# Token sums and two reciprocal rows of a channel-attention kernel, sent through DRAM instead of TensorE

**Trace summary.** The page is one execution under the profiler, slowest core; times in us unless marked ns, Lnnn a source line. Parts: engine busy times, 40 slices in busy tenths (PEclk is TensorE's granted clock), DMA queues, the critical chain, the costliest instruction groups (busy, mean ns, idle before and its releaser), DMA issues.

```text
span 434.0 us, 7018 instructions; the slowest of 8 cores (431.7 to 434.0 us)
## 1 busy us (share of the span) xinstructions
PE 403.6 (93%) x2222; PEld 204.1 (47%) x2222; DVE 366.1 (84%) x628; ACT 287.8 (66%) x621; POOL 137.1 (32%) x150
## 2 busy tenths in 40 slices
PE   3967979999999999999999999999999999999971
PEld 0213435444445445455454545455455555665541
DVE  3888975788988989999999999999786998548886
ACT  1727896886877786877867777766767876535500
POOL 4555642221313131322223122344153444323200
PEclk9996999999999999999999999999999999999995
DMA  7608994344443444435354452777887788735405
GB/s 217 183 1 128 170 147 79 62 76 72 75 72 69 78 75 72 85 62 96 60 89 74 72 97 50 126 126 129 240 161 137 127 146 145 122 69 96 83 0 193
DMA packets 34581, 45.16 MB, mean 104 GB/s; under 512 B 15792, under 2 KB 15856, under 8 KB 34544
## 3 DMA queue, kind: packets, MB, share of 16 engines
q0 software_dynamic: 18144, 33.04, 44.7%
q1 hardware_dynamic: 16400, 11.67, 10.5%
HBM read 6.42 MB, written 2.10 MB: 20 GB/s over the span
## 4 chain that ended last, share of the span: by engine, by line
PE 62%; DVE 19%; issue 7%; ACT 5%; DMA 4%; POOL 0%; SPq 0%; DVEq 0%; ACTq 0%; POOLq 0%
PE ps L972 28%; PE ps L1004 27%; DVE cacc L763 4%; DMA store<-xt 3%; ACT e_ring L568 3%; PE ps L986 2%; DVE weight L783 2%; DVE keep L642 2%; DVE t_ring L743 2%; DVE el_ring L751 2%; PE ps L978 2%; DMA xl<-xTl 1%; DVE stats L614 1%; ACT eh_ring L564 1%; DVE store L905 1%
## 5 line engine op out<-in xcount | busy, mean ns | idle before, releaser
L452 POOL DMA_DIRECT2D zsum<-e_ring x126 | 109.2, 889 | 251.2 <-ACT e_ring L568 225.3
L743 DVE SCALAR_TENSOR_TENSOR t_ring<-ps,shift 128x512 f32<-128x512 f32 x128 | 87.9, 688 | 38.7 <-PE ps L972 28.3
L972 PE MATMUL ps<-xh 128*128 128x512 f16 (+3 forms) x288 | 105.5, 367 | 6.3 <-issue 2.5
L544 ACT ACTIVATE store<-ps,nbias 128x512 f32<-128x512 f32 x128 | 86.7, 679 | 31.4 <-DVE weight L783 28.9
L972 PE MATMUL ps<-xl,xh 128*128 128x512 f16 (+3 forms) x288 | 105.4, 367 | 0.0
L564 ACT ACTIVATE eh_ring<-t_ring 128x512 f16<-128x512 f32 x128 | 80.5, 629 | 37.4 <-DVE t_ring L743 24.9
L972 PE MATMUL ps<-xh,xl 128*128 128x512 f16 (+3 forms) x288 | 105.2, 366 | 0.0
L751 DVE TENSOR_TENSOR el_ring<-e_ring,eh_ring 128x512 f16<-128x512 f32 x128 | 90.2, 705 | 11.8 <-ACT e_ring L568 11.0
L1004 PE MATMUL ps<-el_ring,xTh 128*128 128x512 f16 x256 | 97.0, 379 | 0.0
L1004 PE MATMUL ps<-eh_ring,xTl 128*128 128x512 f16 x256 | 97.0, 379 | 0.0
L1004 PE MATMUL ps<-eh_ring,xTh 128*128 128x512 f16 x256 | 97.0, 379 | 0.0
(11 more groups left out here) (107 smaller groups left out, 278.8 us busy)
## 6 DMA issues: line engine op xcount, KB each, us to landing
zsum<-e_ring POOLq DMA_DIRECT2D x126, 256.0 KB, 3.3
store<-xt SPq DMA_DIRECT2D x8, 512.0 KB, 11.1
store<-xq SPq DMA_DIRECT2D x4, 512.0 KB, 9.9
out<-store SPq DMA_DIRECT2D x8, 256.0 KB, 2.2
xh<-xTh SPq DMA_TRANSPOSE x6, 4.0
xl<-xTl SPq DMA_TRANSPOSE x6, 3.8
w1T<-w1t SPq DMA_DIRECT2D x1, 64.0 KB, 11.6
w2T<-w2t SPq DMA_DIRECT2D x1, 64.0 KB, 11.1
```

What stands on the lines that cost most here:

```text
L452: nc.gpsimd.dma_start(zsum[:, z_copy[v], cols(tile.blk)], e_ring[:, v % E_SLOTS, :], accum_op=ALU.add).then_inc(z_added[v % E_SLOTS], 16)
L544: nc.scalar.activation(store[:, tile.o % EXP_SLOTS, :], ps[:, tile.bank, :], ACT.Exp, bias=nbias[:, n:n + 1], scale=float(2.0 ** (-2 * XS) ...
L743: nc.vector.scalar_tensor_tensor(t_ring[:, tile.v % EXPONENTS, :], ps[:, tile.bank, :], float(2.0 ** (-2 * XS)), shift[:, cols(tile.blk)], ...
L972: last = nc.tensor.matmul(wide(ps[:, slot, new:]), a[:, tile.row, k, :], channels(c, k, tile.blk * TPB + len(kept), TPB - len(kept)), star ...
```

**Starting point.**

- time, median of 3 runs: 435.48 us (435.45 to 435.87)
- the profiled execution: 435.88 us, span 434.0 us on the slowest core
- TensorE busy: 403.6 us (93%)
- VectorE busy: 366.1 us (84%)
- ScalarE busy: 287.8 us (66%)
- TensorE busy from 370 to 420 us: 10.00, 9.91, 9.40, 9.94 and 9.17 us in each 10 us
- share of 16 DMA engines from 390 to 420 us: 0.57, 0.47 and 0.15
- output store of 256 KB, issue to landing: 2.2 us

**Reference program.**

```python
def ref(x, gamma, w1, b1, w2, b2):               # x: (4, 256, 64, 64)
    x_norm = (x - mean(x, 1)) * rsqrt(var(x, 1) + 1e-5)
    x_flat = x_norm.reshape(B, C, H * W)
    correlation = einsum('bcn,bcm->bnm', x_flat, x_flat)
    attn = softmax(correlation, axis=-1)
    context = einsum('bcm,bnm->bcn', x_flat, attn).reshape(B, C, H, W)
    s = mean(context + x, axis=(2, 3))
    h = relu(s @ w1.T + b1)
    cw = sigmoid(h @ w2.T + b2)
    return x + gamma * (context * cw[:, :, None, None])
```

**Modification.** The row of token sums is written to DRAM early and read back with channels on the partitions, as two values for each channel; VectorE adds the two. For the first two own blocks (`SENT = 2`), VectorE only takes the reciprocal; one DMA writes it to DRAM as a row of 512, a second one broadcasts the row to all partitions, into `zsum`'s second copy, which has been read by then. The first two normalisations take their factor from there and stand one tile later in VectorE's order. The last two blocks still go over TensorE, and `gather_sums` waits for the reciprocal before it and no longer for the normalised context.

```diff
@@ -155,6 +155,7 @@
 
 
     Z_LATE = 2
+    SENT = 2
     z_copy, z_prior, newest = {}, {}, {}
     for tile in by_v:
         if tile.v >= len(by_v) - Z_LATE:
@@ -236,6 +237,10 @@
         rz_wide = sb("rz_wide", [P, 2, TPB, P], F16)
         w_pair = sb("w_pair", [P, NT, 2], F16)
         x_row = sb("x_row", [1, CH, C], F32)
+        x_part = sb("x_part", [P, CH, CH], F32)
+        rz_first = sb("rz_first", [P, SENT, TPB], F32)
+        row_dram = nc.dram_tensor("row_dram", [CH, C], F32).ap()
+        rz_dram = nc.dram_tensor("rz_dram", [SENT, BLK], F32).ap()
         xsum = sb("xsum", [P, CH], F32)
         osum = sb("osum", [P, CH], F32)
         base = sb("base", [P, CH], F32)
@@ -285,6 +290,10 @@
         xs_ps = sem("xs_ps")
         xsum_done = sem("xsum_done")
         xrow_done = sem("xrow_done")
+        row_out = sem("row_out")
+        row_in = sem("row_in")
+        rz_out = [sem(f"rz_out{i}") for i in range(SENT)]
+        rz_in = [sem(f"rz_in{i}") for i in range(SENT)]
         xh_done = sem("xh_done")
         xl_done = sem("xl_done")
         xh_across = [sem(f"xh_across{i}") for i in range(2, NB)]
@@ -410,9 +419,24 @@
                 sp.dma_start_transpose(xl[:, n:n + TPB].rearrange("p t k j -> p (t k) j"),
                                        xTl[:, n:n + TPB, :].rearrange("p t c -> p (t c)")).then_inc(xl_across[i - 2], 16)
 
+            wait_apart(sp, (xrow_done, 1))
+            sp.dma_start(row_dram.rearrange("(a t) c -> a t c", a=1), x_row[:]).then_inc(row_out, 16)
+            wait_apart(sp, (row_out, 16))
+            with nc.allow_non_contiguous_dma(reason="two kilobytes"):
+                for k in range(CH):
+                    sp.dma_start(x_part[:, k, :], row_dram[:, k * P:(k + 1) * P].rearrange("t p -> p t")).then_inc(row_in, 16)
+
             wait_apart(sp, (w_done, OTHERS))
             for j in range(QB):
                 sp.dma_start(y[:, j], xq[j]).then_inc(y_ld[j], 16)
+
+            for i in range(SENT):
+                wait_apart(sp, (rz_done, i + 1))
+                with nc.allow_non_contiguous_dma(reason="two kilobytes"):
+                    sp.dma_start(rz_dram[i].rearrange("(t p) -> p t", p=P), rz_first[:, i, :]).then_inc(rz_out[i], 16)
+                wait_apart(sp, (rz_out[i], 16))
+                sp.dma_start(zsum[:, 1, cols(i)], rz_dram[i].rearrange("(a n) -> a n", a=1).broadcast_to([P, BLK])
+                             ).then_inc(rz_in[i], 16)
 
             for j in range(QB):
                 for k in range(CH):
@@ -587,7 +611,7 @@
                 if tile.k == OWN0 + 2:
                     act.wait_ge(wcol_ps, 1)
                     nc.scalar.copy(w_pair[:, :, 0], ps[:, SIDE, W_COL:W_COL + NT]).then_inc(wh_done, 1)
-            act.wait_ge(zb_done, QB)
+            act.wait_ge(zb_done, QB - SENT)
             act.wait_ge(el_done, by_v[-1].v + 1)
             nc.scalar.copy(z_wide, ps[:, side_bank(QB - 1), :]).then_inc(zw_done, 1)
             act.wait_ge(h_ps, 1)
@@ -794,15 +818,19 @@
 
 
                 dve.wait_ge(zs_done, i + 1)
+                if i < SENT:
+                    nc.vector.reciprocal(rz_first[:, i, :], ps[:, SIDE, 0:TPB]).then_inc(rz_done, 1)
+                    return
+                first = 3 * (i - SENT)
                 nc.vector.reciprocal(rz[:], ps[:, side_bank(i), 0:TPB]).then_inc(rchain, 1)
-                dve.wait_ge(rchain, 3 * i + 1)
+                dve.wait_ge(rchain, first + 1)
                 nc.vector.tensor_scalar(rz_pair[:, 0, :], rz[:], float(2.0 ** (ZS - Z_DOWN)), None, ALU.mult).then_inc(rchain, 1)
-                dve.wait_ge(rchain, 3 * i + 2)
+                dve.wait_ge(rchain, first + 2)
                 nc.vector.scalar_tensor_tensor(rz_pair[:, 1, :], rz[:], float(2.0 ** (ZS - Z_DOWN)), rz_pair[:, 0, :],
                                                ALU.mult, ALU.subtract).then_inc(rchain, 1)
-                dve.wait_ge(rchain, 3 * i + 3)
-                if i:
-                    dve.wait_ge(zb_done, i)
+                dve.wait_ge(rchain, first + 3)
+                if i > SENT:
+                    dve.wait_ge(zb_done, i - SENT)
                 nc.vector.tensor_copy(rz_wide[:].rearrange("p a t j -> p (a t) j"),
                                       rz_pair[:].rearrange("p a t -> p (a t)").unsqueeze(2).broadcast_to([P, 2 * TPB, P])
                                       ).then_inc(rz_done, 1)
@@ -810,8 +838,14 @@
             def normalise_context(i):
 
 
-                if i < QB - 1:
-                    dve.wait_ge(zb_done, i + 1)
+                down = XS + ZS
+                if i < SENT:
+                    dve.wait_ge(rz_in[i], 16)
+                    dve.wait_ge(acc_done, OWN_ACC0 + i + 1)
+                    by = zsum[:, 1, cols(i)]
+                    down = XS + Z_DOWN
+                elif i < QB - 1:
+                    dve.wait_ge(zb_done, i - SENT + 1)
                     dve.wait_ge(acc_done, OWN_ACC0 + i + 1)
                     by = ps[:, side_bank(i), :]
                 else:
@@ -820,7 +854,7 @@
                     by = z_wide
                 for k in range(CH):
                     to = cacc[:, k, cols(i)]
-                    nc.vector.scalar_tensor_tensor(to, to, float(2.0 ** -(XS + ZS)), by, ALU.mult, ALU.mult,
+                    nc.vector.scalar_tensor_tensor(to, to, float(2.0 ** -down), by, ALU.mult, ALU.mult,
                                                    accum_out=csum[:, k, i:i + 1]).then_inc(cn_done, 1)
 
             def last_context():
@@ -868,15 +902,18 @@
                     dve.wait_ge(o_ps, 1)
                     nc.vector.tensor_reduce(osum[:], ps[:, SIDE, 0:2 * CH].rearrange("p (k a) -> p k a", k=CH),
                                             AX.X, ALU.add).then_inc(gchain, 1)
-                    nc.vector.tensor_copy(xsum[:], ps[:, SIDE, 2 * CH:3 * CH]).then_inc(xsum_done, 1)
+                    dve.wait_ge(row_in, 16 * CH)
+                    nc.vector.tensor_reduce(xsum[:], x_part[:], AX.X, ALU.add).then_inc(xsum_done, 1)
                     dve.wait_ge(gchain, 1)
                     dve.wait_ge(xsum_done, 1)
                     nc.vector.scalar_tensor_tensor(base[:], osum[:], float(2.0 ** -XS), xsum[:], ALU.mult, ALU.add
                                                    ).then_inc(gchain, 1)
                 if after >= TPB and after % TPB == 0 and after // TPB <= QB - 1:
                     own_sums(after // TPB - 1)
-                if after > TPB and after % TPB == 2 and after // TPB <= QB - 1:
+                if after > TPB and after % TPB == 3 and after // TPB <= SENT:
                     normalise_context(after // TPB - 1)
+                if after == (QB - 1) * TPB + 2:
+                    normalise_context(QB - 2)
                 if after == QB * TPB - 1:
                     own_sums(QB - 1)
             normalise_context(QB - 1)
@@ -1014,7 +1051,7 @@
                     pe.wait_ge(sub_done, by_v[-1].v)
                     pe.wait_ge(copy_done, copies_by(by_v[-1]))
                 elif i:
-                    pe.wait_ge(cn_done, CH * i)
+                    pe.wait_ge(rz_done, i)
                 else:
                     pe.wait_ge(gchain, 1)
                     pe.wait_ge(xsum_done, 1)
@@ -1054,16 +1091,10 @@
                 for t in range(part * QT, (part + 1) * QT):
                     nc.tensor.matmul(ps[:, SIDE, o:o + 2], xTh[:, t, k * P:(k + 1) * P], w_pair[:, t, :],
                                      start=(t == 0), stop=False)
-                    nc.tensor.matmul(ps[:, SIDE, o:o + 1], xTl[:, t, k * P:(k + 1) * P], w_pair[:, t, 0:1],
-                                     start=False, stop=(t == NT - 1))
-
-            def token_sums():
-
-                for k in range(CH):
-                    for t in range(CH):
-                        last = nc.tensor.matmul(ps[:, SIDE, 2 * CH + k:2 * CH + k + 1], x_row[0:1, t, k * P:(k + 1) * P],
-                                                ones[0:1, :], start=(t == 0), stop=(t == CH - 1))
-                last.then_inc(o_ps, 1)
+                    last = nc.tensor.matmul(ps[:, SIDE, o:o + 1], xTl[:, t, k * P:(k + 1) * P], w_pair[:, t, 0:1],
+                                            start=False, stop=(t == NT - 1))
+                if part and k == CH - 1:
+                    last.then_inc(o_ps, 1)
 
             pe.wait_ge(consts, 7)
             for i in range(4):
@@ -1127,11 +1158,9 @@
                     weight_columns()
                 if OWN0 + TPB <= k < OWN0 + TPB + CH:
                     other_sums(k - OWN0 - TPB, 1)
-                if k == OWN0 + TPB + CH - 1:
-                    token_sums()
                 if after >= TPB - 1 and after % TPB == TPB - 1 and after // TPB < QB - 1:
                     gather_sums(after // TPB)
-                if after >= TPB and after % TPB == 1:
+                if after >= (SENT + 1) * TPB and after % TPB == 1:
                     spread_sums(after // TPB - 1)
```

**Outcome.** The edit cost 7.9% of the run time.

The changed kernel takes 469.99 us (median of 4 runs, 469.71 to 470.28) against 435.63 us for the kernel before on the same chip: ratio 1.0785 (95% interval 1.0772 to 1.0799), 34.4 us slower. The profiled execution took 470.28 us; its slowest core, core 4, has a span of 468.8 us. Medians are of all executions, while ratios leave out those in which one die ran slower, so a ratio can differ slightly from the quotient of two medians.

What follows compares the result with a forecast made beforehand. The prediction took TensorE to bound the sixteen tiles of the four own blocks, with a VectorE and ScalarE chain at the end. It summed 435.5 - 2.2 - 0.4 + 0.7 + 0.3 = 433.9 us, range 432.6 to 435.5.

Steps and rivals of the forecast that it cites:

- the round trip: Reciprocals through DRAM: two transfers of 3.3 us or less plus issue, 5 to 7 us; fits or stalls VectorE up to 1.5 us.
- the charge of 0.3 us: Added to the time for VectorE possibly stalling, by up to 1.5 us, on the reciprocals' trip through DRAM.
- The rival that was named: 4-byte writes and broadcast over 9 us; VectorE holds back last low part over 3 us: 436.6 us; slower by over 0.2%: 0.10.
- the first block's trip: First own block's reciprocals through DRAM: ends in a gap that VectorE has anyway, with no separate charge.
- The 1.0 us of the eight token-sum matmuls: On TensorE, over the own blocks' tiles: these matmuls go, saving 1.0 us.
- The trip of the token sums: Token sums through DRAM: said to be long over, with no charge.
- TensorE's wait for the whole sums: TensorE waited 1.1 us; the first two normalisations now stand behind the sums, so about 0.4 us should go.
- The 0.7 us charged for moving the second block's normalisation: On VectorE, 1.2 us of work moves ahead of the last low part, with about 0.2 us slack; partly covered.
- The gain from the spreading matmuls that left: On TensorE, two of four reciprocal-spreading groups go: 1.25 us, from 2.5 us for 32 matmuls.

**Why the prediction was wrong.**

The time was forecast at 433.9 us, between 432.6 and 435.5; it is 469.99 us.

- **The main cause.** The reciprocals of each of the first two own blocks go to DRAM as 512 pieces of 4 bytes, each a neighbour of the next. Such a write takes 18.4 us to land on the slowest core, and the broadcast behind it another 4.8 to 5.8 us. VectorE, in order, reached the product with the reciprocals about 6 and 8 us after each reciprocal and stood still for another 17.6 and 16.5 us: 34.1 us of waiting, against 34.4 us lost. With the reciprocals written as 128 pieces of 16 bytes, the write landed in 1.4 to 1.6 us on the slowest core and the kernel took 443.5 us. Two writes in neighbouring 4-byte pieces that nothing reads, added to the kernel before, cost it 20.5 us; with the pieces 2 KB apart they landed in 1.8 to 4.0 us and cost nothing (436.18 against 436.11 us).
- **The step that failed.** The prediction priced the round trip at 5 to 7 us, from sum transfers of 256 KB that land in 3.3 us, and charged 0.3 us for it. That compared by bytes. The round trip measured 23 to 24 us, about four times as much, and the charge of 0.3 us stands against 34.1 us of waiting. The rows held no scattered write to DRAM: the sum transfers stay in SBUF and the output rows are 2 KB long. So the price of the nearest row was no bound, since that row had another direction and another size of piece.
- **The rival that was named** had the right mechanism, a trip so long that VectorE holds back the tiles behind it, but only for one block, over 9 us, and with 436.6 us as its time. Held out to 24 us, and for both blocks, it is what happened. The prediction also let the first block's trip end in a gap that VectorE has anyway, and charged nothing for it. That was wrong in the same way: the gap there was 1.9 us in the kernel before, and the wait 17.6.
- **A cost that was not thought of.** The write also holds up transfers that have nothing to do with it. The Trainium skill, "DMA: Bandwidth & Descriptors", section "Back-pressure in remote DMA", says of transfers between cores that stalled writes also stall the other queues of the same DMA engine. The traces show the like inside one core, with sum transfers at 20.4 and 14.8 us instead of 3.3 us behind writes that nothing reads. In the changed kernel this seems to lie mostly under VectorE's own wait: GpSimd waited 15.5 us for a sum transfer until 409.9, and VectorE for its broadcast until 414.0.
- **What was right.** The 1.0 us of the eight token-sum matmuls is real: with the token sums alone sent through DRAM, the kernel took 435.14 against 436.51 us, ratio 0.9972. The trip of the token sums was long over, as forecast, about 320 us early. TensorE's wait for the whole sums, of which the prediction took off 0.4 us, went from 1.1 us to none, but under the long waits it gained nothing that can be read. The 0.7 us charged for moving the second block's normalisation can't be read there either. The gain from the spreading matmuls that left can't be read in the changed kernel, as its waits cover it.
- **The clock.** The prediction had no term for it. In the two long waits, with TensorE idle, the granted clock fell from 1.00 to 0.50 of full speed, that is 1.2 GHz. The eight spreading matmuls of the third block then took 1.03 us instead of 0.62. From the third reciprocal to the end the kernel took 3.4 us more than before, 2.4 of them at the lower clock; the other 1.0 us is in the landing of the last output stores.
- **A theory that fell on the way.** 18.4 us over 512 pieces looked like 36 ns for each. It is not a price per piece. With transfers alone, one after another, in the kernel before, 256 neighbouring pieces took 7.7 to 17.3 us, and 512 pieces 2 KB apart 2.4 to 4.3 us.

**What to carry to other kernels.**

Price a DMA by its pieces and by where they fall in memory, not by its bytes: if no row of the trace has the same direction and the same size of piece, the range has to be wide, and the transfer is best measured alone first. Turn data on the side that reads: a write of 2 KB as one row or in 16-byte pieces landed in 1 to 6 us and a scattered 4-byte read in 2 to 3 us, while the same 4-byte pieces scattered on the writing side took up to 22 us. A slow write is not made harmless by letting nobody wait for it, as the transfers of other queues stand behind it.

**What the runs showed of the hardware that was not expected.**

- 4-byte writes to DRAM: 512 neighbours 8.8 to 22.4 us, the same 2 KB apart 2.4 to 4.3 us, 128 pieces of 16 bytes 1.8 to 3.7 us, with SyncE otherwise idle. The Trainium skill, "DMA: Bandwidth & Descriptors", section "Specifications", says that transfers under 512 B are done as read-modify-write. The reading back itself is seen in no run here, and size alone does not decide: the pieces 2 KB apart are just as small, and fast.
- The records of the pieces are short though the write is long: in the trace of the changed kernel 528 packets of 4 bytes of the first write started within about 1 us, most of them 8 ns long, while the 2 KB packets of the sum transfer in flight went from 0.19 us to 3 us and more each.
- Which part of the trip is slow differs by core: on cores 2, 5 and 7 the write landed in 7.4 to 9.0 us and the broadcast behind it took about 15 to 16.4 us, on cores 0 and 4 it was 16.9 to 18.5 and 4.8 to 5.8 us. The sum is 22 to 25 us on all eight cores. A time to landing read on one core alone would have blamed the wrong transfer there.
- A gather that loads every fourth fp32 column as its weights took 2.03 us for eight matmuls where neighbouring columns took 1.05 us.
